# Another order of each engine's work within the four phases of a transformer tower's step

### What is the reference?

```python
x = input_weight * x_emb + position_weight * pos_emb
for l in range(N_LAYERS):
    xn = _layernorm(x, ln1_w[l], ln1_b[l])
    qkv = xn.reshape(B, S, HEADS, HEAD_DIM).transpose(0, 2, 1, 3)
    scores = jnp.einsum('bhsd,bhtd->bhst', qkv, qkv) * scale + bias
    attn = jax.nn.softmax(scores, axis=-1)
    out = jnp.einsum('bhst,bhtd->bhsd', attn, qkv)
    x = x + out.transpose(0, 2, 1, 3).reshape(B, S, EMB_DIM)
    xn = _layernorm(x, ln2_w[l], ln2_b[l])
    h = jax.nn.gelu(xn @ w1[l] + b1[l], approximate=False)
    x = x + (h @ w2[l] + b2[l])
```

### What does the change do?

Before, each engine had one order of the pieces of a step, with small differences by phase. Now each of VectorE, GpSimd, ScalarE and TensorE has an order of its own for each of the four phases. The pieces are the same functions as before (those that stood inline got names), the instructions and their number per step are the same, and so are PSUM banks and buffers. One wait is added, of `squares2` for `rstd2`, as its buffer now needs it. In phase 0 TensorE's `shift` of heads 4 and 5 stands before `outputs` and `scores(st, 0, 3)`, and VectorE's `add_bias(st, 2)` before `peaks(st, 0, 3)`. In phases 1 to 3 `shift` of heads 2 and 3 stands before `scores(st, 0, 2)`. In phase 2 ScalarE does `exps(st, 0)` before the squares. GpSimd's new order is cut below.

```diff
@@ VectorE @@
+                def step(st):
+                    if st.phase == 0:
+                        total1(st)
+                        add_bias(st, 0)
+                        peaks(st, 0, 1)
+                        divide(st, -2, 1)
+                        prepare(st)
+                        squares1(st)
+                        peaks(st, 0, 2)
+                        add_bias(st, 1)
+                        divide(st, -1, 0)
+                        add_bias(st, 2)
+                        peaks(st, 0, 3)
+                        peaks(st, 1, 0)
+                        squares2(st)
+                        add_bias(st, 3)
+                        total2(st)
+                        next_w1(st)
+                    elif st.phase == 1:
+                        peaks(st, 0, 1)
+                        total1(st)
+                        add_bias(st, 0)
+                        divide(st, -2, 1)
+                        add_bias(st, 1)
+                        squares1(st)
+                        peaks(st, 0, 2)
+                        prepare(st)
+                        peaks(st, 0, 3)
+                        add_bias(st, 2)
+                        add_mlp(st, 0)
+                        divide(st, -1, 0)
+                        squares2(st)
+                        add_bias(st, 3)
+                        peaks(st, 1, 0)
+                        total2(st)
+                    elif st.phase == 2:
+                        peaks(st, 0, 1)
+                        add_bias(st, 0)
+                        total1(st)
+                        add_bias(st, 1)
+                        divide(st, -2, 1)
+                        squares1(st)
+                        peaks(st, 0, 2)
+                        divide(st, -1, 0)
+                        peaks(st, 0, 3)
+                        add_bias(st, 2)
+                        squares2(st)
+                        prepare(st)
+                        add_mlp(st, 1)
+                        add_bias(st, 3)
+                        peaks(st, 1, 0)
+                        total2(st)
+                        next_w2(st)
+                    elif st.phase == 3:
+                        peaks(st, 0, 1)
+                        total1(st)
+                        add_bias(st, 0)
+                        divide(st, -2, 1)
+                        add_bias(st, 1)
+                        squares1(st)
+                        peaks(st, 0, 2)
+                        divide(st, -1, 0)
+                        add_bias(st, 2)
+                        peaks(st, 0, 3)
+                        prepare(st)
+                        squares2(st)
+                        add_bias(st, 3)
+                        peaks(st, 1, 0)
+                        total2(st)
...
@@ ScalarE @@
+                def step(st):
+                    if st.phase == 0:
+                        copy_out(st, 0)
+                        high_z(st)
+                        square1(st)
+                        exps(st, 0)
+                        gelus(st)
+                        exps(st, 1)
+                        copy_out(st, 1)
+                        exps(st, 2)
+                        square(st, -3, xc2[:], s.xc2, sq2, s.sq2)
+                        high_q(st)
+                        copy_qt(st)
+                        copy_v(st)
+                        copy_y(st, 0)
+                        exps(st, 3)
+                        copy_zt(st)
+                    elif st.phase == 1:
+                        copy_out(st, 0)
+                        square1(st)
+                        high_z(st)
+                        exps(st, 0)
+                        exps(st, 1)
+                        copy_out(st, 1)
+                        copy_qt(st)
+                        square(st, -3, xc2[:], s.xc2, sq2, s.sq2)
+                        exps(st, 2)
+                        exps(st, 3)
+                        copy_v(st)
+                        high_q(st)
+                        copy_zt(st)
+                    elif st.phase == 2:
+                        high_z(st)
+                        copy_y(st, 1)
+                        copy_out(st, 0)
+                        exps(st, 0)
+                        square1(st)
+                        square(st, -3, xc2[:], s.xc2, sq2, s.sq2)
+                        exps(st, 1)
+                        copy_out(st, 1)
+                        copy_qt(st)
+                        exps(st, 2)
+                        copy_v(st)
+                        copy_zt(st)
+                        exps(st, 3)
+                        high_q(st)
+                    elif st.phase == 3:
+                        copy_out(st, 0)
+                        square1(st)
+                        high_z(st)
+                        exps(st, 0)
+                        exps(st, 1)
+                        copy_qt(st)
+                        square(st, -3, xc2[:], s.xc2, sq2, s.sq2)
+                        copy_out(st, 1)
+                        copy_v(st)
+                        exps(st, 2)
+                        copy_zt(st)
+                        exps(st, 3)
+                        high_q(st)
...
@@ TensorE @@
-                    weigh(st, -1, 0, (2, 3))
-                    scores(st, 0, 1)
-                    shift(st, 0)
-                    shift(st, 1)
                     if st.phase == 0:
+                        weigh(st, -1, 0, (2, 3))
+                        scores(st, 0, 1)
+                        shift(st, 0)
+                        shift(st, 1)
                         hidden(st, 0)
-                    if st.phase == 1:
-                        back_outputs(st, 0)
-
-                    weigh(st, -1, 1, (0, 1))
-                    scores(st, 0, 2)
-                    shift(st, 2)
-                    shift(st, 3)
-                    back(st, 0)
-                    if st.phase == 0:
-
+                        weigh(st, -1, 1, (0, 1))
+                        scores(st, 0, 2)
+                        shift(st, 2)
+                        shift(st, 3)
+                        back(st, 0)
                         hidden(st, 1)
                         weigh(st, -1, 1, (2, 3))
                         hidden(st, 2)
                         hidden(st, 3)
+                        shift(st, 4)
+                        shift(st, 5)
                         outputs(st, 0)
-                    else:
+                        scores(st, 0, 3)
                         turn_q(st)
-                    if st.phase == 2:
+                        weigh(st, 0, 0, (0, 1))
+                        scores(st, 1, 0)
+                        back(st, 1)
+                        shift(st, 6)
+                        shift(st, 7)
+                        turn_z(st)
+                    elif st.phase == 1:
+                        weigh(st, -1, 0, (2, 3))
+                        scores(st, 0, 1)
+                        back_outputs(st, 0)
+                        shift(st, 0)
+                        shift(st, 1)
+                        weigh(st, -1, 1, (0, 1))
+                        shift(st, 2)
+                        shift(st, 3)
+                        scores(st, 0, 2)
+                        weigh(st, -1, 1, (2, 3))
+                        back(st, 0)
+                        turn_q(st)
+                        scores(st, 0, 3)
+                        shift(st, 4)
+                        shift(st, 5)
+                        turn_z(st)
+                        weigh(st, 0, 0, (0, 1))
+                        shift(st, 6)
+                        shift(st, 7)
+                        scores(st, 1, 0)
+                        outputs(st, 1)
+                        back(st, 1)
+                    elif st.phase == 2:
+                        scores(st, 0, 1)
+                        weigh(st, -1, 0, (2, 3))
+                        shift(st, 0)
+                        shift(st, 1)
+                        turn_q(st)
+                        shift(st, 2)
+                        shift(st, 3)
+                        scores(st, 0, 2)
+                        weigh(st, -1, 1, (0, 1))
+                        weigh(st, -1, 1, (2, 3))
+                        back(st, 0)
+                        scores(st, 0, 3)
+                        shift(st, 4)
+                        shift(st, 5)
                         back_outputs(st, 1)
-
-                    if st.phase:
+                        turn_z(st)
+                        weigh(st, 0, 0, (0, 1))
+                        scores(st, 1, 0)
+                        shift(st, 6)
+                        shift(st, 7)
+                        back(st, 1)
+                    elif st.phase == 3:
+                        weigh(st, -1, 0, (2, 3))
+                        scores(st, 0, 1)
+                        shift(st, 0)
+                        shift(st, 1)
+                        weigh(st, -1, 1, (0, 1))
+                        shift(st, 2)
+                        shift(st, 3)
```

(152 more changed lines are left out.)

### Where does the old version spend its time?

The page is one execution under the profiler, slowest core; times in us unless marked ns, Lnnn a source line. Parts: engine busy times, 40 slices in busy tenths (PEclk is TensorE's granted clock), DMA queues, the critical chain, the costliest instruction groups (busy, mean ns, idle before and its releaser), DMA issues. The chain is left out here.

```text
span 3986.8 us, 139385 instructions
## 1 busy us (share of the span) xinstructions
PE 3487.8 (87%) x50593; PEld 2256.2 (57%) x50593; DVE 2539.2 (64%) x4872; ACT 2810.2 (70%) x6343; POOL 2183.7 (55%) x3042
## 2 busy tenths in 40 slices
PE   5888989898889888988899989488888888599999
PEld 3555555555555555555555555267777777344443
DVE  5877777777777777777777777345555554422222
ACT  2788878888888788878888888356666664266665
POOL 3666666666666666666666664225555544333333
PEclk7999999999999999999999999599999999699999
DMA  3322222232222322222233222000000000133332
GB/s 96 92 83 83 85 86 85 85 87 82 82 83 86 87 83 82 86 82 85 85 87 87 85 84 60 1 3 3 3 3 3 3 3 3 38 69 74 68 75 61
DMA packets 247584, 250.56 MB, mean 63 GB/s; under 512 B 42320, under 2 KB 242384, under 8 KB 242896
## 3 DMA queue, kind: packets, MB, share of 16 engines
q1 hardware_dynamic: 247120, 244.29, 22.2%
HBM read 138.81 MB, written 105.38 MB: 61 GB/s over the span
## 5 line engine op out<-in xcount | busy, mean ns | idle before, releaser
L404 DVE TENSOR_REDUCE mx<-scores 128x8 bf16<-128x1024 f32 x768 | 937.9, 1221 | 524.0 <-PE scores L698 516.0
L574 ACT ACTIVATE prob<-scores 128x512 f32<-128x512 f32 x768 | 457.8, 596 | 234.8 <-PE scores L716 222.9
L577 ACT ACTIVATE prob<-biased 128x512 f32<-128x512 f32 x768 | 485.0, 631 | 187.9 <-DVE biased L414 186.4
L528 POOL TENSOR_TENSOR rstd<-var,minus_half 128x4 f32<-128x4 f32 x384 | 394.8, 1028 | 291.7 <-DVE var L481 291.5
L414 DVE TENSOR_TENSOR biased<-scores,bias 128x512 f32<-128x512 f32 x768 | 522.2, 680 | 0.0
L733 PE MATMUL attended<-prob,v 128*32 128x128 f32 x12288 | 497.0, 280 | 13.6 <-issue 12.8
L710 PE MATMUL scores<-neg_ident,mx 128*128 128x128 bf16 x6144 | 479.8, 221 | 1.4 <-DVE mx L404 1.4
L698 PE MATMUL scores<-right,left 32*128 32x128 f16 x6144 | 305.4, 217 | 191.1 <-ACT prob L574 138.2
L1664 ACT ACTIVATE m_hid<-m_bank,m_b 128x512 f32<-128x512 f32 x512 | 324.0, 683 | 204.5 <-PE m_bank L1625 204.5
L716 PE MATMUL scores<-bias,ident 128*128 128x512 f16 x1536 | 461.2, 382 | 0.0
L733 PEld LDWEIGHTS attended<-prob,v 128*32 128x32 f32 x12288 | 290.4, 109 | 191.1 <-issue 110.9
(11 more groups left out here) (267 smaller groups left out, 7021.4 us busy)
## 6 DMA issues: line engine op xcount, KB each, us to landing
q_image<-qt SPq DMA_DIRECT2D x768, 128.0 KB
left<-q_image SPq DMA_DIRECT2D x384, 128.0 KB, 2.1
right<-q_image SPq DMA_DIRECT2D x384, 128.0 KB, 2.3
m_gate_rows<-gates_dram SPq DMA_DIRECT2D x64, 512.0 KB, 6.2
out<-x_sb SPq DMA_DIRECT2D x8, 512.0 KB, 3.8
moe_w_sb<-moe_w SPq DMA_DIRECT2D x1, 1024.0 KB, 6.5
hid<-mlp SPq DMA_DIRECT2D x1, 768.0 KB, 4.8
bias<-c_bias SPq DMA_DIRECT2D x2, 256.0 KB, 3.1
```

The source lines that it names most:

```text
L404: e.tensor_reduce(mx[:, 2 * (pair % 2):2 * (pair % 2) + 2, :], pairs_ps[:, pair % 2].rearrange("p h (b t) -> p h b t", t=S), AX.X, ALU.max ...
L528: e.tensor_tensor(rstd[:], var[:], c.minus_half[:, 0:GB], ALU.pow).then_inc(rooted, 1)
L574: e.activation(prob[:, 2 * pair + 1, :], score_ps[(2 * pair + 1) % SBANKS][:], ACT.Exp, scale=SCALE).then_inc(s.exped, 1)
L577: e.activation(prob[:, 2 * pair, :], biased[:, pair % 2, :], ACT.Exp, scale=SCALE).then_inc(s.exped, 1)
```

### What were the times without the change?

| | |
|---|---|
| time, median of 3 runs (range) | 3987.13 us (3985.83 to 3989.28) |
| the profiled execution | 3988.61 us, span 3986.8 us, granted TensorE clock 0.972 |
| busy over the whole span | TensorE 87%, ScalarE 70%, VectorE 64%, GpSimd 55% |
| busy between 400 and 2,400 us | TensorE 1789.61, VectorE 1539.82, ScalarE 1623.54, GpSimd 1316.75 us of 2000, clock 1.00 |

### Faster or slower?

Change in run time: -4.3%.

The changed kernel takes 3814.84 us (median of four runs, 3812.59 to 3815.6) against 3987.85 us before: 0.9568 of the time, interval 0.9555 to 0.9581, so 173 us less where 91 us was forecast, and below the range.

A forecast was written before the change was run, and what follows sets the result against it. TensorE was taken as the bound, lacking mostly score bank waits; phase gains of 0.4, 0.4, 0.8 and 0.3 us make 1.9 us a round, times 48 rounds 91 us, so 3987 - 91 = 3896 us, range 3840 to 3970.

The forecast's parts named there:

- its waits for score banks: In the tower, score matmuls wait for exponentials and biased scores: 150.2 us over 40 rounds, 3.75 us a round.
- the share, 1.9 of the 3.75 us a round: Of the tower's score bank waits, 1.9 us a round comes back, 91 us over 48 rounds; the whole 3.75 won't.
- the sum over the phases: Gain per tower round: 0.4 us in phase 0, 0.4 in phase 1, 0.8 in phase 2, 0.3 in phase 3.
- The waits for the gelus: TensorE's waits for gelus in the tower, 35.1 us or 0.9 a round, were to stay.
- the next limit: VectorE has little slack outside phase 0; its four maxima of 1.22 us a step become the limit.
- shifts put into TensorE's waits: Phases 1 to 3: a pair's shifts precede the next scores, putting about 0.9 us of work before waits of 0.44 and 1.03.
- The strongest way to the other side: In-order queues make one 1.22 us maximum late in each of three phases: 86 us lost, 4073 us; slower 0.12.

The follow-up runs named there:

- the three moves: Kernel before, with TensorE's shifts ahead of scores or outputs, VectorE's biases ahead of maxima, ScalarE's phase 0 exponentials ahead of square and copy: 3898.79 us.

### Why was the prediction right in its direction and wrong in its size?

The main cause of the outcome: TensorE hardly waits for its score banks any longer, because the four engines' queues now fit one another. Before, its score matmuls waited 104.8 us for exponentials and 30.4 us for biased scores between 400 and 2,200 us; after, 7.1 us and nothing that is listed. TensorE's idle time per round of four steps falls from 5.29 to 1.69 us, and the round from 49.98 to 46.39 us; 48 rounds of 3.59 us are 172 of the 173 us. That the fit does it is shown by each engine's old order put back alone, which costs 246 us (TensorE), 282 (VectorE), 58 (ScalarE) and 44.5 us (GpSimd); which single moves make the fit is shown for about half of the gain. TensorE's busy time per round, 44.7 us, doesn't change, nor does the clock.

- **Right: what bounds the kernel and where the gain would lie.** The prediction took TensorE as the bound and its waits for score banks, 3.75 us a round, as what could be won, with nothing to gain behind the tower. Those waits are down to 0.18 us, and by the last round's gelus the changed kernel is 171.7 us ahead, so that next to nothing was won behind the tower.
- **Wrong: the share, 1.9 of the 3.75 us a round.** The term that failed is the sum over the phases (0.4, 0.4, 0.8 and 0.3 us for phases 0 to 3), phase 3 above all. In one round before, TensorE's score matmuls waited 0.44 us in phase 1, 1.03 us in phase 2, and besides (TensorE's timeline: one more wait of phase 2, four of phase 3, two of phase 0):

```profile
1208.92 0.40 PE L698 MATMUL scores<-right,left 32*128 32x128 f16 x8 [0.16 <-DVE biased L414]
...
1211.67 0.40 PE L698 MATMUL scores<-right,left 32*128 32x128 f16 x8 [0.35 <-DVE biased L414]
...
1214.13 0.40 PE L698 MATMUL scores<-right,left 32*128 32x128 f16 x8 [0.46 <-ACT prob L574]
...
1216.96 0.40 PE L698 MATMUL scores<-right,left 32*128 32x128 f16 x8 [0.22 <-DVE biased L414]
...
1219.37 0.40 PE L698 MATMUL scores<-right,left 32*128 32x128 f16 x8 [0.23 <-ACT prob L574]
...
1233.74 0.40 PE L698 MATMUL scores<-right,left 32*128 32x128 f16 x8 [0.54 <-ACT prob L574]
...
1236.19 0.40 PE L698 MATMUL scores<-right,left 32*128 32x128 f16 x8 [0.27 <-ACT prob L574]
```

  In one round after, beside a wait of 0.35 us for the gelus, only these are left (of phases 3, 0 and 1):

```profile
1224.43 0.62 PE L850 MATMUL scores<-neg_ident,mx 128*128 128x128 bf16 x8 [0.16 <-DVE mx L404]
...
1241.37 0.64 PE L873 MATMUL attended<-prob,v 128*32 128x128 f32 x16 [0.28 <-ACT out_t L694]
...
1244.84 0.40 PE L838 MATMUL scores<-right,left 32*128 32x128 f16 x8 [0.23 <-ACT prob L677]
```

  So the score matmuls had 1.26 us to win in phase 3, in four short waits, and 1.10 us came after the new wait of 0.16 us for maxima, where the prediction put 0.3. Phase 2 had 1.19 us and gave all of it, where 0.8 was put. Phase 0 had 0.81 us, all of which went, with a new wait of 0.28 us, where 0.4 was put. Phase 1 gave only 0.21 us of its 0.44, where 0.4 was put. The waits for the gelus, which the prediction held fixed, fell by another 0.49 us a round on average, from 1.10 to 0.61.
- **Wrong: that VectorE, with little time left outside phase 0, would become the next limit and hold back half of the gain.** It does have hardly any gap from 1211 to 1234 us in the changed kernel, and yet TensorE waits for its maxima only 0.17 us a round. With VectorE's old order among the other new ones the kernel took 4096.78 us, and with only the turn of its biases and maxima restored 3928.91: the same work in another turn is worth 168 us. In the round read of the changed kernel VectorE still has 5.69 us of idle time in phase 0.
- **Half right: shifts put into TensorE's waits.** The mechanism exists, but TensorE's whole new order alone won nothing by it. With only TensorE's new order the kernel took 4040.67 us, 56 us more than before. VectorE still took the next pair's maxima (1.2 us) ahead of the bias that the moved shifts had made ready, and the scores waited up to 1.4 us for a biased bank: 102.5 us between 400 and 2,200 us where it was 30.4, while their wait for exponentials fell from 104.8 to 36.9. That explains why nothing was won; a part of the 56 us lies in a longer busy time of TensorE, 69.1 instead of 68.2 ns a matmul, whose reason stays open. With the shifts and VectorE's bias moved together in phases 1 to 3, and in phase 0 too, and all else as before, the kernel took 3913.97 us, 72 us less than before; these moves weren't run on one engine alone. With ScalarE's exponentials of pair 2 ahead of a square and a copy in phase 0 as well, it took 3898.79 us.
- **The strongest way to the other side was real, but isn't in this change.** It said that one maximum of 1.22 us in front of something awaited, in each of three phases, would cost 86 us. With VectorE's old order among the other new ones, that is what happens: score matmuls wait 157.7 us for biased banks between 400 and 2,200 us, and the kernel took 4096.78 us, 282 us more than the changed kernel.
- **Not foreseen: what the rest of the orders is worth.** From the changed kernel, ScalarE's old order alone costs 58 us (3873.17 us) and GpSimd's 44.5 us (3859.36 us), though GpSimd is busy only 57% of the span (71% of the stretch in the tower). The prediction gave GpSimd no term. The losses of single engines add up to 631 us, far over the 173: they aren't shares of the gain, but prices of a mismatch. Which single moves hold the 84 us between the three moves and the changed kernel stays open.

The Trainium skill ("TensorE: Matmul & The Clock Gate", in the section on the array as 16 arrays of 32×32) says that ScalarE, VectorE and GpSimd take their queues strictly in order, and that TensorE can only pull weight loads ahead. The trace agrees for VectorE: with TensorE's new order alone, a bias whose input was there stood in VectorE's queue behind maxima of 1.21 us, and the scores that needed it waited 1.35 us.

### What carries over to other kernels?

Where several engines in order share a few banks, a move in one engine's queue may need its counterpart in the partners' queues: find the producer and the consumer of the bank and give both the same turn, and time the pair, not the half. A half of a good change can lie on the wrong side of zero, here by 56 us with TensorE's new order alone and by 76 and 112 us with TensorE or VectorE left out. When the engine that sets the time is idle because of handovers, and its partners have idle time in the same round, ask of each wait whether anything but the order makes it; here nearly all of 3.75 us a round came from the order.

### What did the runs show that was not expected?

- Three of the four engines in the new order can be slower than none: with TensorE left in the old order the kernel took 4061.14 us, with VectorE left so 4096.78, and the kernel before 3985.05.
- An engine with hardly a gap over 23 us doesn't have to delay the one that waits for it: VectorE in the changed kernel, with 38 waits of 0.2 us at most for maxima in 1,800 us.
- GpSimd's order alone is worth 44.5 us at 57% busy: its old order made TensorE wait 17.5 us for `q` between 400 and 2,200 us, and ScalarE 23.9 us for `z` instead of 1.4.
- TensorE's busy time, as the profile models it, isn't fixed by its work: between 400 and 2,200 us it was 68.2 ns a matmul in the kernel before and 68.3 in the changed kernel, but 69.1 with TensorE's new order alone and 69.5 with VectorE's old order put back. The reason stays open.
